# Last stage of a two-layer decoder: gates spread by one transfer per expert, and the small loads first with a semaphore of their own

**Trace summary.** How to read it: one execution, slowest core, us unless ns; L and a number is a source line. 1 busy time by engine, 2 the same in 40 slices (tenths; PEclk the granted TensorE clock), 3 DMA queues, 4 the chain that set the end, 5 groups by cost and what they waited for, 6 DMA issues and landing times. The chain is left out here.

```text
span 4033.9 us, 40612 instructions
## 1 busy us (share of the span) xinstructions
PE 2853.6 (71%) x11696; PEld 1813.1 (45%) x11696; DVE 2492.0 (62%) x7770; ACT 1079.2 (27%) x2754; POOL 975.2 (24%) x1217
## 2 busy tenths in 40 slices
PE   4755982999586777577767766453279798878686
PEld 2323552676443445355445544341124465545453
DVE  4995654454329998998999899938744251111111
ACT  1013550343033333333333433211100231111111
POOL 2650003000314544454445445410031100000000
PEclk6657995999667788786878786775589899999998
DMA  2000003555232111212212211000010311111111
GB/s 83 0 0 14 6 1 136 160 164 169 83 101 69 55 64 57 84 41 77 71 53 64 69 58 45 19 31 1 9 53 0 89 58 53 45 54 45 54 49 46
DMA packets 177338, 234.80 MB, mean 58 GB/s; under 512 B 32089, under 2 KB 135197, under 8 KB 177118
## 3 DMA queue, kind: packets, MB, share of 16 engines
q1 hardware_dynamic: 174046, 223.81, 17.0%
q0 software_dynamic: 3072, 8.39, 0.7%
HBM read 170.56 MB, written 61.60 MB: 58 GB/s over the span
## 5 line engine op out<-in xcount | busy, mean ns | idle before, releaser
L2062 DVE MATCH_REPLACE8 a_rest<-a_best,a_rest 128x416 f32<-128x416 f32 (+54 forms) x1308 | 606.1, 472 | 0.0
L2070 DVE MAX8 a_best<-a_rest 128x8 f32<-128x416 f32 (+54 forms) x1308 | 567.4, 476 | 0.0
L3043 DVE TENSOR_TENSOR tl_hT<-tl_act_out,tl_gate 128x512 f32<-128x512 f32 x128 | 88.6, 692 | 570.2 <-DMA tl_gate<-l_gates 450.6
L1745 PE MATMUL a_pat<-a_kp,a_probs 128*128 128x128 f32 x1344 | 281.7, 380 | 210.9 <-POOL a_kp L1964 205.6
L1745 PEld LDWEIGHTS a_pat<-a_kp,a_probs 128*128 128x128 f32 x1344 | 248.9, 277 | 292.1 <-POOL a_kp L1964 267.9
L2003 POOL TENSOR_SCALAR a_probs<-a_mixed,a_best 128x120 f32<-128x120 f32 (+12 forms) x208 | 285.9, 1375 | 329.3 <-DVE a_best L2074 308.5
L2826 PE MATMUL tl_py<-tl_w,tl_hT 128*128 128x256 f32 x1024 | 258.5, 397 | 139.0 <-DVE tl_hT L3043 139.0
L1726 PE MATMUL a_psc<-a_kT,branch 64*128 64x264 f32 (+3 forms) x640 | 226.0, 609 | 182.5 <-ACT a_stage L1828 181.8
L2826 PEld LDWEIGHTS tl_py<-tl_w,tl_hT 128*128 128x128 f32 x1024 | 192.2, 194 | 251.0 <-DVE tl_hT L3043 209.9
L1726 PEld LDWEIGHTS a_psc<-a_kT,branch 64*128 64x128 f32 x640 | 118.7, 261 | 273.1 <-ACT a_stage L1828 247.2
L2807 PE MATMUL tl_ph<-xT,tl_w 128*128 128x512 f32 x512 | 240.8, 593 | 0.0
(11 more groups left out here) (421 smaller groups left out, 5309.5 us busy)
## 6 DMA issues: line engine op xcount, KB each, us to landing
f_w<-in_L_ffn_W SPq DMA_DIRECT2D x39, 1024.0 KB, 5.7
tl_gate<-l_gates SPq DMA_DIRECT2D x128, 256.0 KB
l_scores<-a_stage SPq DMA_DIRECT2D x32, 528.0 KB, 2.7
l_scores<-a_stage SPq DMA_DIRECT2D x32, 400.0 KB, 2.4
l_scores<-a_stage SPq DMA_DIRECT2D x32, 272.0 KB, 2.1
f0o_w<-in_L_ffn_W SPq DMA_DIRECT2D x8, 1024.0 KB, 12.5
sorted_x<-z_blank SPq DMA_DIRECT2D x1, 4992.0 KB, 17.0
f_xs<-sorted_x SPq DMA_DIRECT2D x39, 128.0 KB, 5.3
```

Source lines behind the costliest of these rows:

```text
L1745: ins = pe.matmul(pat[:, at + c, :], probs[:, g % 4, c * P:(c + 1) * P], kp[:, g % 4, :], start=True, stop=True)
L2062: last[a] = signal(dve.match_replace(rest[:, a, 0:wd], best[:, a, q - 1, :], rows_of[a] if q == 1 else rest[:, a, 0:wd], GONE))
L2070: last[a] = signal(dve.max(best[:, a, q, :], rest[:, a, 0:wd]))
```

**Old kernel.**

- time, median of 3 runs: 4064.18 us (4058.31 to 4065.22)
- the profiled execution's own time: 4035.73 us
- its span in the trace: 4033.9 us
- mean granted TensorE clock over the span: 0.811
- busy in the span: PE, DVE, ACT, POOL: 71%, 62%, 27%, 24%
- `weighted` L3043: busy, and DVE idle before it: 88.6 us, 570.2 us, of it 450.6 us ended by the gate transfer
- share of the chain that ended last: gate transfers: 13% of the span

**Computes.**

```python
def _L1_ffn_ref(x, router_w, router_b, w1, b1, w2, b2, sw1, sb1, sw2, sb2):
    ...
    probs = jax.nn.softmax(xf @ router_w + router_b, axis=-1)
    ...
        return (acc + cw[:, None] * h, None)
    ...
        return jax.nn.silu(xf @ W1 + B1) @ W2 + B2
    ...
    return (routed + shared).reshape(b_, s_, d_)
...
x = _layernorm(x + _L1_ffn_ref(x, ...), axis=-1)
```

**Modification.** A pair's gates are loaded by two transfers, one per expert, each repeating one row of 512 on 64 partitions, where one transfer with a source of [2, 64 (repeated), 512] did both; the count of the slot's semaphore doubles. At the head, the three small loads that the first MLP needs (`gf` twice, `bm1`) are issued ahead of the two MLP weights and counted by a new semaphore `gain_in`; ScalarE waits for that one first, and for the other nine small loads only ahead of the experts' loop.

```diff
+        gain_in, small_in = sem("gain_in"), sem("small_in")
...
             def _(sp):
+                with nc.allow_non_contiguous_dma(reason="biases and gains onto partitions"):
+                    for i, v in enumerate(("L1_xattn_g_ffn", "L1_xattn_b_ffn")):
+                        sp.dma_start(gf[:, i, :], d[v].rearrange("(k p) -> p k", p=P)).then_inc(gain_in, 16)
+                    sp.dma_start(bm1[:], d["L1_xattn_b1"].rearrange("(k p) -> p k", p=P)).then_inc(gain_in, 16)
                 sp.dma_start(wm1[:], d["L1_xattn_W1"].rearrange("(k p) n -> p k n", p=P)).then_inc(mlp_in, 16)
                 sp.dma_start(wm2[:], d["L1_xattn_W2"].rearrange("(k p) n -> p k n", p=P)).then_inc(mlp_in, 16)
-                with nc.allow_non_contiguous_dma(reason="biases and gains onto partitions"):
-                    for i, v in enumerate(("L1_xattn_g_ffn", "L1_xattn_b_ffn")):
-                        sp.dma_start(gf[:, i, :], d[v].rearrange("(k p) -> p k", p=P)).then_inc(small_in, 16)
-                    sp.dma_start(bm1[:], d["L1_xattn_b1"].rearrange("(k p) -> p k", p=P)).then_inc(small_in, 16)
...
-                    sp.dma_start(gate[:, r % 4, :],
-                                 G.l1_gates[b, 2 * n:2 * n + 2, :].unsqueeze(1).to_broadcast([2, F1, S])
-                                 ).then_inc(gate_in[r % 4], 16)
+                    for e in range(2):
+                        sp.dma_start(gate[F1 * e:F1 * e + F1, r % 4, :], G.l1_gates[b, 2 * n + e].partition_broadcast(F1)
+                                     ).then_inc(gate_in[r % 4], 16)
...
-                act.wait_ge(small_in, 16 * 12)
+                act.wait_ge(gain_in, 48)
                 turned("nf", 0)
...
                 turned("n2", 2)
+                act.wait_ge(small_in, 16 * 9)
                 for x in range(B * ITEMS):
...
-                    dve.wait_ge(gate_in[r % 4], 16 * (r // 4 + 1))
+                    dve.wait_ge(gate_in[r % 4], 32 * (r // 4 + 1))
```

More of the change, by code:

```diff
@@ L2627, in l1_tail @@
         pT = [ps(f"pT{i}", [P, S]) for i in range(2)]
-        mlp_in, expert_in, w2_in, small_in = sem("mlp_in"), sem("expert_in"), [sem(f"w2_in{i}") for i in range(2)], sem("small_in")
+        mlp_in, expert_in, w2_in = sem("mlp_in"), sem("expert_in"), [sem(f"w2_in{i}") for i in range(2)]
+        gain_in, small_in = sem("gain_in"), sem("small_in")
         moments, rooted, h_ready, x_ready = sem("moments"), sem("rooted"), sem("h_ready"), sem("x_ready")
@@ L2669, in _ @@
             def _(sp):
+                with nc.allow_non_contiguous_dma(reason="biases and gains onto partitions"):
+                    for i, v in enumerate(("L1_xattn_g_ffn", "L1_xattn_b_ffn")):
+                        sp.dma_start(gf[:, i, :], d[v].rearrange("(k p) -> p k", p=P)).then_inc(gain_in, 16)
+                    sp.dma_start(bm1[:], d["L1_xattn_b1"].rearrange("(k p) -> p k", p=P)).then_inc(gain_in, 16)
                 sp.dma_start(wm1[:], d["L1_xattn_W1"].rearrange("(k p) n -> p k n", p=P)).then_inc(mlp_in, 16)
                 sp.dma_start(wm2[:], d["L1_xattn_W2"].rearrange("(k p) n -> p k n", p=P)).then_inc(mlp_in, 16)
-                with nc.allow_non_contiguous_dma(reason="biases and gains onto partitions"):
-                    for i, v in enumerate(("L1_xattn_g_ffn", "L1_xattn_b_ffn")):
-                        sp.dma_start(gf[:, i, :], d[v].rearrange("(k p) -> p k", p=P)).then_inc(small_in, 16)
-                    sp.dma_start(bm1[:], d["L1_xattn_b1"].rearrange("(k p) -> p k", p=P)).then_inc(small_in, 16)
+                with nc.allow_non_contiguous_dma(reason="biases onto partitions"):
                     sp.dma_start(b1[:], d["L1_ffn_b1"].rearrange("(n a) h -> (a h) n", a=2)).then_inc(small_in, 16)
@@ L2728, in _ @@
                 pool.wait_ge(ones, 1)
-                pool.wait_ge(small_in, 16 * 12)
+                pool.wait_ge(small_in, 16 * 9)
                 for b in range(B):
@@ L2844, in _ @@
                 turn("n2", 0)
-                pe.wait_ge(small_in, 16 * 12)
+                pe.wait_ge(small_in, 16 * 9)
                 scores(0)
@@ L3051, in _ @@
                     normal_h(b)
-                dve.wait_ge(small_in, 16 * 12)
+                dve.wait_ge(small_in, 16 * 9)
                 dve.wait_ge(biased, 1)
```

**Effect.** The kernel now needs 4.5% less time.

| | before | after |
|---|---|---|
| time, median of 4 runs | 4064.7 us (4058.31 to 4069.04) | 3881.16 us (3879.76 to 3884.81) |
| ratio after / before, 95% interval | | 0.9551 (0.9539 to 0.9563) |
| profiled execution's own time / span | 4035.73 / 4033.9 us | 3884.81 / 3883.0 us |
| last stage: first load issued, to the end of the span | 3138.59 us, 895.3 us | 3168.32 us, 714.7 us |

The change takes 183.5 us off the median. The profiled execution of before reached the last stage about 30 us earlier than the one of after, though nothing ahead of the stage differs in the code; the two spans are therefore not subtracted, only the stage: 895.3 - 714.7 = 180.6 us.

What follows compares the result with a forecast made beforehand. The prediction took gate transfers on two engines to bound the experts' loop, and TensorE after the change. Saving 156 us in the loop and 5 us at the head gives 4064.18 - 161 = 3903 us, range 3875 to 3940.

Steps and rivals of the forecast that it cites:

- both terms of the forecast gain: Whole kernel: 156 us saved in the experts' loop and 5 us at the head, together 161 us.
- The gates set the pace of the loop, on two engines.: Experts' loop before: gate transfers on two engines set the pace, batches 182.0 us apart; 40 items of TensorE work would be 137.6.
- A transfer per expert spreads, and TensorE then bounds the loop.: Experts' loop: outer dimension 64 spreads over most engines, a pair's gates land well within 3.44 us, TensorE bounds the loop.
- The second issue per pair: Experts' loop: the second issue costs about 0.43 us; two per item stay far under 3.44 us.
- The loop saves 156 us.: Experts' loop, from 3303.22 to the last row: 718.6 us falls to 562 us, removing 156 us.
- The forecast loop of 562 us: Experts' loop after: 158 items at 3.44 us are 543.5 us, plus batch ends and the last batch's router work.
- four ends of a batch: Experts' loop: four batch ends at about 3.4 us each, an estimate added to the items' 543.5 us.
- the router's work: Experts' loop: the router's work of the last batch adds about 5 us, an estimate.
- The head saves 5 us.: Head of last stage: ScalarE idled 9.91 us; with gains first, MLP weights become the next limit, so 5 us counted.
- Slower, if a one-row transfer stays on one engine, at about 4700 us.: Experts' loop: a pair's two transfers queue on one engine, twice the 5.7 us pace, adding some 640 us; chance of slower 0.03.
- A lower TensorE clock under steady work: TensorE in the experts' loop: a milder miss in which its clock drops under steady work; no size or own chance given.

**Why the prediction was right, and where its sizes were off.**

The forecast was 3903 us (3875 to 3940), faster; measured were 3881.16 us. The direction and the mechanism came as forecast. The time lies 6 us inside the lower end of the range, since both terms of the forecast gain were put too low.

The main cause of the gain is that the old gate transfer ran on two DMA engines only, because its source had an outer dimension of 2, and that this was slower than TensorE. The old transfers moved a flat 49 GB/s on 13.0% of 16 engines, a pair every 5.35 us against 3.44 us of TensorE work. With the rest of the change kept and one transfer per pair again, but with a source of four rows, the rate doubled to about 100 GB/s and the kernel took 3882.19 us, all of the gain. With two transfers per pair whose sources had an outer dimension of 2, it took 4118.78 us, none of it. So in these runs neither the number of transfers nor the bytes decide, but the outer dimension of the source.

The Trainium skill (DMA: Bandwidth & Descriptors, section "Why a DMA increments its semaphore by 16 and not by 1") states the rule: a transfer uses the largest number of engines, up to 16, that divides the slowest dimension (of those above 1) of both sides. By that rule the old form gets 2 engines, the form with four rows 4, and the new form 16. The traces agree: 13.0% of 16 engines for 2, 0.26 of 16 and twice the rate for 4. For 16 they agree if each engine adds one small packet to a transfer: beside its rows a transfer carried 2 packets under 512 bytes in the old form, 4 with four rows, which are the numbers of the busy engines (2.1 and 4.2), and 16 in the new form, where up to 0.85 of 16 engines were busy at once.

Point by point:

- *The gates set the pace of the loop, on two engines.* Right, as above. With the gates alone changed the kernel took 3894.52 us, 168.2 us less than before.
- *A transfer per expert spreads, and TensorE then bounds the loop.* Right: in the changed kernel TensorE is busy 139.46 us of a batch's 139.46 us, and the multiply no longer waits for a transfer. The second issue per pair cost nothing visible: an issue takes 0.59 us in the median, two are 1.2 us of 3.44 us.
- *The loop saves 156 us.* The mechanism was right and this term mis-sized: it saved 169.5 us (718.6 to 549.1 us). The forecast loop of 562 us was 13 us too long. It put 3.4 us on each of four ends of a batch, 8 us too much: between the third item and the last row lie three, each of 139.46 - 40 x 3.44 = 1.86 us, for TensorE has only the row of 8 matmuls of the output bias there (1.73 us) and goes straight on to the next batch. It put 5 us on the router's work, which shows as 3.4 us (134.10 us for the first batch's last 38 items, against 38 x 3.44 = 130.7 us). And the last batch takes 3.4 us less than the two before it (136.04 us), because behind its last two items no hidden units of a next batch have to be formed.
- *The head saves 5 us.* Mis-sized: the first MLP matmul starts 10.0 us earlier in the stage, and with the head alone changed the kernel was 11.1 us faster. The 5 us allowed for the MLP weights as the next limit, without a row for when they land: they land 8.6 us after the issue of the second of them, and the matmul starts 10.7 us into the stage. They share that limit with ScalarE, whose output was ready only 0.14 us before the matmul; with the head alone changed, the trace puts the matmul's wait down to ScalarE. So weights that land earlier would, by these traces, gain about 0.1 us and no more.
- *Slower, if a one-row transfer stays on one engine, at about 4700 us.* This did not come: each lands in 2.9 us. The 4700 us were also added up too low, for at the forecast's pace of 5.7 us a pair, another 5.7 us for each of 128 pairs are 730 us and not 640.
- *A lower TensorE clock under steady work* did not come either: the granted clock was 1.00 (2.4 GHz) through three batches of unbroken TensorE work. It was in the old loop, where TensorE waited for gates, that the clock fell at times: the mean was 0.98 from 3838.48 to 4021.78 us, and 0.50 (1.2 GHz) from 4015 to 4020 us, after 5 us of which TensorE was busy 2.34.

The two mis-sized terms are 13.5 and 5 us of the 22 us between forecast and result. The last matmul row adds 1.6 us (3.43 us at the clock of 0.50 in the profiled execution before, 1.74 us after), which, like some 2 us of the loop's 169.5, hang on where the clock fell in that one execution: with the head alone changed the last row took 1.74 us and the loop 716.7 us. The remaining 2 us are no more than the spread of the runs.

**What to carry to other kernels.**

A steady, low DMA rate while a consumer waits, as here 49 GB/s on 13.0% of 16 engines, can mean a transfer that sits on few engines and not a lack of bandwidth: look at the outer dimension of its source, above all where a small dimension leads a broadcast. Either split it so that the repeated dimension leads, or store the source so that its leading dimension is larger; as many engines are enough as bring the transfer under its consumer's pace, and here 4 were (3882.19 us, against 3881.16 us with 16). When two profiled executions differ ahead of the changed code, measure from the start of the changed stage, and look at the granted clock at both ends.

**What was not expected of the hardware.**

The time that an issue takes in SyncE's row was here mostly the wait for transfers ahead of it. The gate issues of the kernel before (min/median/max in ns, first and last start):

```profile
L2717 SPq DMA_DIRECT2D tl_gate<-l_gates x128: 482/5222/6296, 3296.6 to 3997.5; - x128
```

and with an outer dimension of 4, for as many rows and bytes:

```profile
L2721 SPq DMA_DIRECT2D tl_gate<-l_gates x128: 507/507/747, 3314.4 to 3852.6; - x128
```

An issue of 128 rows takes about 0.5 us; the rest of the 5.2 us was the transfers ahead of it. In the run with two transfers per pair cut by positions, the chain that ended last even names the issues and not the transfers, 12% of the span, though its DMA rate was flat on 2.2 engines all the while:

```profile
SPq L2721 12%; DMA tl_gate<-l_gates 2%; PE tl_py L2830 2%; PE tl_ph L2811 2%; PE tl_ph L2784 1%; PE tl_py L2798 1%; DMA tl_wm<-in_L_xattn_W 0%; DVE tl_hT L3048 0%; PE tl_pT L2766 0%; PE tl_py L2836 0%; ACT xT L2890 0%; DVE tl_stats L2963 0%; ACT xT L2887 0%; ACT tl_act_out L2916 0%; PE tl_pT L2757 0%
```

Long issues show at the head as well, behind the 2 MB of MLP weights. In the changed kernel the issue of one small load took 7.75 us; before, five small loads stood there and shared the time (0.57, 0.80, 0.90, 3.43 and 2.82 us). The small loads behind the weights landed 1.6 us later in the stage than before (GpSimd starts 20.9 us into it, where it was 19.3 us). Nothing on the chain that ended last waited for them.
